# Pair scores of groups: the members' transposes as column-tiled matmuls, at the end of a quad's TensorE work

### What does this kernel compute?

```python
v = person_embed[group]                       # 512 x 48 x 256
e = v[:, iu, :] * v[:, ju, :]                 # all pairs i < j: 1128 per group
h = sigmoid(e @ W1 + b1)                      # 256 -> 30
a = sigmoid(h @ W2 + b2)[..., 0]              # the gate of each pair
second = einsum('bpd,bp,d->b', e, softmax(a, axis=1), p)
out = sigmoid(sum(first_embed[group]) + second) * 2 - 1
```

### What was edited?

A transpose was one instruction for a tile. It becomes four ordinary matmuls, each with 32 columns of the gathered rows as weights and the identity's columns p0 to p1 as what moves, over all 128 partitions. The transposes of the heads take the same helper. `transpose_quad(quad + 2)` goes from between the gates and the second half's scores to the end of the quad's loop, behind the members' scores. In one quad of eight VectorE takes 14 ring rows in place of 16 and GpSimd the other two.

```diff
-    ROWS_DVE = (15, 15, 15, 16, 15, 15, 15, 15)
+    ROWS_DVE = (15, 15, 15, 15, 14, 15, 15, 15)
...
+                def transpose(to, rows, p0, p1):
+
+                    for x in range(0, P, CT):
+                        last = nc.tensor.matmul(to[x:x + CT, :], rows[:, x:x + CT], ident[:, p0:p1], start=True, stop=True)
+                    return last
...
                     for c in range(CH):
                         for j, p0, p1, col in parts:
-                            last = nc.tensor.transpose(members[:, quad % 2, c * QB * G + col:c * QB * G + col + p1 - p0],
-                                                       gathered[p0:p1, slot, j, c * P:(c + 1) * P], ident[p0:p1, p0:p1])
+                            at = c * QB * G + col
+                            last = transpose(members[:, quad % 2, at:at + p1 - p0], gathered[:, slot, j, c * P:(c + 1) * P],
+                                             p0, p1)
                     last.then_inc(s_members, 1)
...
-                    return nc.tensor.transpose(by_member[:, col:col + rows],
-                                               heads_rows[r0:r0 + rows, slot, j, c * P:(c + 1) * P],
-                                               ident[r0:r0 + rows, r0:r0 + rows])
+                    return transpose(by_member[:, col:col + rows], heads_rows[:, slot, j, c * P:(c + 1) * P], r0, r0 + rows)
...
                     pe.wait_ge(s_edve, quad + 1)
-                    if quad + 2 < QUADS:
-                        transpose_quad(quad + 2)
                     pe.wait_ge(s_epool, quad + 1)
                     make_scores(quad, 1).then_inc(s_score, 1)
...
                     last.then_inc(s_by_member, 1)
+                    if quad + 2 < QUADS:
+                        transpose_quad(quad + 2)
```

### Where does the old version spend its time?

The page is one execution under the profiler, slowest core; times in us unless marked ns, Lnnn a source line. Parts: engine busy times, 40 slices in busy tenths (PEclk is TensorE's granted clock), DMA queues, the critical chain, the costliest instruction groups (busy, mean ns, idle before and its releaser), DMA issues.

```text
span 777.0 us, 43869 instructions
## 1 busy us (share of the span) xinstructions
PE 748.9 (96%) x19976; PEld 428.5 (55%) x19976; DVE 747.8 (96%) x441; ACT 683.9 (88%) x1675; POOL 673.0 (87%) x362
## 2 busy tenths in 40 slices
PE   4899999999999999999999999999999999999997
PEld 1454555555555555555556555555555555555553
DVE  6998999999999999999999999999999999999997
ACT  3999999898989899999999999899998999999644
POOL 7988898988888888998889898898888989889875
PEclk9999999999999999999999999999999999999998
DMA  4232323323232322423223332332223223232622
GB/s 54 49 49 39 54 45 50 51 43 48 45 59 42 50 46 39 62 46 47 47 43 54 48 52 48 47 50 45 49 44 54 48 43 53 41 50 48 181 61 60
DMA packets 25593, 40.55 MB, mean 52 GB/s; under 512 B 16764, under 2 KB 17008, under 8 KB 25408
## 3 DMA queue, kind: packets, MB, share of 16 engines
q0 software_dynamic: 10368, 28.55, 24.7%
q1 hardware_dynamic: 13592, 9.19, 4.3%
q10 hardware_dynamic: 1448, 0.01, 0.1%
HBM read 33.17 MB, written 4.48 MB: 48 GB/s over the span
## 4 chain that ended last, share of the span: by engine, by line
PE 87%; ACT 8%; DMA 2%; issue 2%; SPq 1%; POOL 0%; DVE 0%; DVEq 0%; ACTq 0%
PE score L551 47%; PE by_member L563 17%; PE members L537 14%; PE gates_of L575 8%; ACT scaled L698 5%; PE by_member L544 2%; ACT hidden L738 1%; DMA scaled<-sum_rows 1%; SPq L295 1%; DMA heads_rows<-in_table_dram,heads_idx 1%; ACT hidden L740 0%; ACT ringed L688 0%; DMA raw_soon<-in_r_group_dram 0%; POOL gathered L312 0%; DMA gate_rows<-gates 0%
## 5 line engine op out<-in xcount | busy, mean ns | idle before, releaser
L463 DVE TENSOR_TENSOR pairs<-members,ringed 128x3696 f32<-128x3696 f32 x128 | 512.3, 4002 | 17.6 <-ACT ringed L689 8.1
L343 POOL TENSOR_TENSOR pairs<-ringed 128x1680 f32<-128x1680 f32 (+2 forms) x128 | 453.8, 3546 | 46.7 <-PE score L551 36.1
L551 PE MATMUL score<-pairs,weights 128*32 128x431 f32 x4096 | 428.8, 533 | 1.4 <-issue 1.2
L698 ACT ACTIVATE scaled<-heads,weights 128x192 f32<-128x192 f32 (+1 forms) x992 | 418.4, 617 | 0.0
L312 POOL DMA_INDIRECT gathered<-in_table_dram,person_idx x186 | 180.5, 970 | 37.8 <-issue 30.9
L469 DVE TENSOR_TENSOR pairs<-members,ringed 128x1344 f32<-128x1344 f32 (+2 forms) x128 | 202.1, 1579 | 0.0
L563 PEld LDWEIGHTS by_member<-ringed,scaled 128*32 128x32 f32 x12288 | 158.4, 110 | 73.7 <-issue 62.7
L551 PEld LDWEIGHTS score<-pairs,weights 128*32 128x32 f32 x4096 | 114.8, 109 | 133.1 <-issue 117.7
L563 PE MATMUL by_member<-ringed,scaled 128*32 128x47 f32 (+4 forms) x12288 | 164.8, 205 | 6.5 <-ACT scaled L698 3.1
L738 ACT ACTIVATE hidden<-score,bias 128x862 f32<-128x862 f32 x127 | 125.5, 988 | 32.6 <-PE score L551 27.7
L537 PE MATMUL members<-ident,gathered 128*128 128x128 f32 (+1 forms) x512 | 128.4, 302 | 5.7 <-DMA gathered<-in_table_dram,soon_idx 3.8
(11 more groups left out here) (88 smaller groups left out, 88.6 us busy)
## 6 DMA issues: line engine op xcount, KB each, us to landing
gate_rows<-gates SPq DMA_DIRECT2D x372, 5.9 KB
gathered<-in_table_dram,person_idx POOLq DMA_INDIRECT x186, 3.8
sum_rows<-hidden SPq DMA_DIRECT2D x124, 17.6 KB
scaled<-gate_rows SPq DMA_DIRECT2D x1, 1692.0 KB, 9.4
scaled<-sum_rows SPq DMA_DIRECT2D x1, 1692.0 KB, 13.8
scaled<-gate_rows SPq DMA_DIRECT2D x1, 493.5 KB, 4.2
scaled<-sum_rows SPq DMA_DIRECT2D x1, 493.5 KB, 6.1
heads_rows<-in_table_dram,heads_idx POOLq DMA_INDIRECT x24, 4.2
```

The lines of the kernel that those rows point to most:

```text
L343: nc.gpsimd.tensor_tensor(rows_of(quad, k0, ROWS + 1 - k0), repeated(ringed[:, quad % STEP, :, XH:G], ROWS + 1 - k0), ring_from(quad, k0, ...
L463: nc.vector.tensor_tensor(rows_of(quad, 1, ROWS_FIRST), repeated(here[:, :, XH:G], ROWS_FIRST), ring_from(quad, 1, ROWS_FIRST), ALU.mult). ...
L551: last = nc.tensor.matmul(score[CT * t:CT * (t + 1), quad % 2, s, 0:BANK], weights[:, c, :], pairs[:, quad % 2, c, t, s * BANK:(s + 1) * B ...
L698: last = nc.scalar.activation(to, by, ACT.Copy, scale=weights[:, c, h:h + 1])
```

### How long did it take before?

| | before |
|---|---|
| time, median of 3 | 778.89 us (776.59 to 779.79) |
| the profiled execution's own time, its span | 778.72 us, 777.0 us |
| mean granted clock of TensorE | 0.995 of full |
| busy PE / DVE / ACT / POOL | 748.9 / 747.8 / 683.9 / 673.0 us |
| chain that ended last, by engine | PE 87%, ACT 8%, DMA 2%, issue 2%, SPq 1% |
| chain, by line | L551 47%, L563 17%, L537 14%, L575 8%, L698 5%, L544 2% |
| L537 PE, members' transposes | 512 instructions, 128.4 us busy, mean 302 ns of one |
| L750 ACT, tanh of the gates | 31 instructions, 17.9 us busy, mean 577 ns |
| L698 ACT, scaled weights | 992 instructions, 418.4 us busy, mean 617 ns |
| DVE idle before L463 | 17.6 us, 8.1 of it behind ACT's L689 |

### What was predicted before the run?

An order of waits between TensorE and ScalarE was to bound the kernel: 6.3 us a quad against 5.83, 60 us, plus waits of 15 and 16, less 6 at the ends; 778.9 + 85 = 862 us, range 824 to 890.

### What happened to the run time?

The edit cost 18.7% of the run time.

The changed kernel takes 923.80 us, median of 4 (922.60 to 926.47), against 779.34 us, also the median of 4: a ratio of 1.187 (95% interval 1.183 to 1.191), 144 us more. The profiled execution took 923.32 us, its span is 920.1 us, and TensorE's granted clock was 0.996.

What follows compares the result with a forecast made beforehand.

Steps and rivals of the forecast that it cites:

- the one that was named: On ScalarE, quad q+2's copy precedes quad q's tanh; with transposes ending the quad, TensorE's gates wait for that tanh.
- The loop of TensorE and ScalarE: From transposes' end to gates: handover 0.13 us, copy and both tanhs 2.09, head copies 0.15, back 0.1; 2.47 us a quad.
- the tanh of the gates: On ScalarE, now ahead of TensorE's gates: an extra wait of 0.58 us, 31 times, 15 us in all.
- The gates' stage: TensorE's gates in each quad, taken as 0.61 us of the 6.3 us a quad.
- the second scores: TensorE's scores of the quad's second half, taken as 1.41 us of the 6.3 us a quad.
- Late scaled weights: A block's last scaling ends 1.1 us after the members' scores want it, 15 times, 16 us in all.
- the members' scores: TensorE's stage ahead of the moved transposes, taken as 0.98 us of the 6.3 us a quad.
- The transposes as column tiles: TensorE's transposes as column-tiled matmuls: 0.7 us a quad, where they had taken 0.99 us.
- VectorE's lighter share: VectorE loses two ring rows in eight quads, 0.09 us a quad; 11 us won if the copy's delay is absorbed.
- the case in which the late copy costs nothing: Strongest opposite case: delay absorbed, both engines keep pace, VectorE ends at 766 us; faster by over 0.5% was given 0.07.

### Why was the prediction wrong?

The prediction was 862 us, in a range of 824 to 890; the kernel took 923.8 us. The direction and the mechanism held, the size did not.

**The main cause is the one that was named.** ScalarE copies quad q+2's members ahead of its tanh of quad q, in program order. With the transposes at the end of the quad the copy can only start there, the tanh comes behind it, and TensorE's gates, one stage later, wait for the tanh: TensorE's idle time ahead of the gates is 100 us after the change, 0.5 us before. With the transposes put back in their old place alone the kernel took 809.0 us; with the move alone and nothing else of the change, 936.5 us; with TensorE's order as changed but both tanhs ahead of the copies on ScalarE, 834.0 us against 923.8. So the place costs 115 us (157 with the old form), and 90 us of it go away with ScalarE's order.

**The loop of TensorE and ScalarE.** It was put at 2.47 us from the transposes' end to the gates, plus 0.12 us a quad for the tanh of the gates ahead of them; measured, 2.54 us on the mean with that tanh in it. The gates' stage was put at 0.61 and took 0.51, the transposes at 0.7 and took 0.69, the second scores at 1.41 and took 1.61, of which 0.13 was reckoned apart, as late scaled weights. These terms held, within 0.1 us.

**Late scaled weights.** They were put at 16 us, and the trace has 21.2 us of TensorE's idle time behind them in 16 waits: a little more, but not the miss.

**The step that failed is the members' scores, 0.98 us in the sum; they took 1.51 us.** 0.53 us in 128 quads are 68 us, where the prediction missed by 62. (Its terms as written add up to 864 us and not 862, which changes nothing.) The figure came from one quad of the timeline, and a fast one: the members' scores that start at 403.24 us in the kernel before, and the next first scores behind them:

```profile
404.22 1.65 PE L551 MATMUL score<-pairs,weights 128*32 128x431 f32 x16
```

In the kernel before, the mean over 110 quads was 1.18 us already, 0.20 us more or 26 us in all. The rest, 0.33 us, is new. GpSimd waits for the late copies, so its gathers are issued just while TensorE makes the members' scores. With the gathers moved ahead of the multiplication, the stage fell to 1.19 us on the mean and 0.97 us in most quads. The kernel gained only 10 us by it (913.5 us): its transposes and heads grew, and stops behind instruction packets rose from 8 to 48 us, so the slow stage was not all to be won.

**The transposes as column tiles.** The prediction took their shorter stage for a gain without a price. At the end of the quad the form, with VectorE's lighter share, is worth 13 us (923.8 against 936.5 us). In the old place, with VectorE's lighter share, it costs 30 us (809.0 against 779.4): TensorE has 48,016 matmuls and weight loads for 39,952, and 65 us of stops within 640 us end 1.15 to 1.6 us after a packet of instructions has landed. With each transpose one ordinary matmul of 128 columns in the old place there are 41,104 of them and the stops went back to 7 us, but the transposes took 1.04 us and the kernel 802.2 us. So it is shown that the stops go with this form and its instructions; that TensorE lacks instructions in them is read from when they end. A form that has neither cost wasn't tried.

**VectorE's lighter share** (15 rows for 16 in one quad of eight, 14 for 15 in the next) was put at 11 us of gain in the case in which the late copy costs nothing. In the changed kernel VectorE was idle for 166.8 us behind the copies alone, so it is unlikely to have told; by itself it wasn't tried.

**What stays open.** With both tanhs first, 55 us over the kernel before remain, 45 with whole transposes. VectorE's waits for late copies (84 and 70 us) and TensorE's longer stages both lie in them, and no run parts them.

### What carries over to other kernels?

When a producer moves later within a loop, look in each consumer's program order for what stands behind the wait for it: an instruction that doesn't need the data waits all the same, and its own consumers with it. Take a stage's length from its mean over many turns, not from one turn of a timeline. Where TensorE is full, count instructions as well as columns: many short matmuls can shorten a stage and still cost time.

### What did the runs show of the hardware?

Short matmuls in great number can hold TensorE up. In the kernel with the column tiles in the old place, with 188 packets and 3.08 MB on its instruction queue, 16.4 KB each, 91 stops ended 1.15 to 1.6 us after a packet had landed, and they were up to about 1.2 us long in the quads shown. This reads as TensorE out of instructions; no run shows that wait itself. The Trainium skill, "Runtime: NRT & Kernel Launch", section "Instruction fetch mechanics", says that an engine's instructions are streamed in blocks of 16 KiB or 256 instructions, and that the cost of a block's boundary is mostly hidden. The trace agrees on the size of a block; on the second point it agrees for the kernel before (stops in that band at the level of chance), and differs for the tiled form in the old place (91 stops, 65 us in 640 us), where the measurement decides.

The members' scores, the same 96 matmuls and 96 weight loads, took from 0.97 us to about 1.4 us, and in the changed kernel the long ones had a gather's issue beside them: from first to last matmul, 76 with over 0.3 us of a gather's issue beside them took 1.60 us on the mean, 16 with none took 0.94 us. Moving the gathers made most of them short. In the kernel before, 61 with as much of it took only 1.15 us, so a gather's issue alone is not enough. By what path the one slows the other no run here shows.

As an ordinary fp32 matmul with 128 columns of weights a transpose is two matmul instructions. The four transposes of a quad took 1.04 us so, 0.94 us as one instruction each, and 0.69 us as column tiles at the quad's end.
